# Layer 1 start of a two-layer transformer block: queries turned before the selection of keys, selection split into the first group of heads

**Profile.** The page is one execution under the profiler, slowest core; times in us unless marked ns, Lnnn a source line. Parts: engine busy times, 40 slices in busy tenths (PEclk is TensorE's granted clock), DMA queues, the critical chain, the costliest instruction groups (busy, mean ns, idle before and its releaser), DMA issues.

```text
span 1213.4 us, 29180 instructions
## 1 busy us (share of the span) xinstructions
PE 1031.1 (85%) x10030; PEld 693.5 (57%) x10030; DVE 804.4 (66%) x1978; ACT 606.3 (50%) x1758; POOL 440.2 (36%) x375
## 2 busy tenths in 40 slices
PE   1768999998788999987798999987779999985993
PEld 1444666666444767665455666755435776764652
DVE  7637576676667667676775667676785767676442
ACT  1532556555443555655533555655525565552552
POOL 3404622502334441503443351422355153230452
PEclk9888999998898999999898999999899999997997
DMA  8940000000000000000000000000030000000225
GB/s 133 231 186 9 2 2 2 2 2 19 12 1 10 1 2 2 2 2 21 11 1 10 2 2 2 2 8 15 10 104 11 2 2 2 2 19 14 73 69 165
DMA packets 44658, 35.43 MB, mean 29 GB/s; under 512 B 21857, under 2 KB 37417, under 8 KB 44481
## 3 DMA queue, kind: packets, MB, share of 16 engines
q1 hardware_dynamic: 37952, 26.97, 8.5%
q0 software_dynamic: 2272, 4.69, 1.2%
q10 hardware_dynamic: 4272, 1.70, 0.5%
HBM read 17.24 MB, written 16.45 MB: 28 GB/s over the span
## 4 chain that ended last, share of the span: by engine, by line
PE 59%; DVE 21%; issue 9%; SPq 5%; DMA 3%; ACT 1%; DVEq 1%; POOL 0%; ACTq 0%; POOLq 0%
PE bank L1412 45%; PE bank L1459 11%; DVE probT L823 3%; SPq L530 3%; DVE nmax L900 2%; DVE arena L1047 2%; SPq L534 2%; PE bank L1526 1%; DVE og L849 1%; PE bank L1520 1%; DMA results<-arena 1%; DVE x L851 1%; DMA arena<-results 1%; DVE nmax L897 1%; PE bank L1738 1%
## 5 line engine op out<-in xcount | busy, mean ns | idle before, releaser
L1274 ACT ACTIVATE prob<-bank,nmax 128x128 f32<-128x128 f32 (+3 forms) x512 | 263.3, 528 | 115.1 <-DVE nmax L900 73.2
L1412 PE MATMUL bank<-arena 32*128 32x384 f32 (+3 forms) x3328 | 268.6, 460 | 22.4 <-DVE arena L1047 22.4
L900 DVE TENSOR_REDUCE nmax<-bank 128x1 f32<-128x128 f32 (+2 forms) x384 | 171.9, 503 | 122.6 <-PE bank L1412 122.6
L1412 PEld LDWEIGHTS bank<-arena 32*128 32x128 f32 x3328 | 153.8, 192 | 107.1 <-issue 46.6
L1459 PE MATMUL bank<-cst,prob 128*128 128x128 f32 x1280 | 179.8, 283 | 29.2 <-ACT prob L1274 11.5
L1459 PEld LDWEIGHTS bank<-cst,prob 128*128 128x128 f32 x1280 | 147.9, 145 | 60.1 <-ACT prob L1274 35.7
L1230 ACT ACTIVATE probT<-bank 128x512 f32<-128x512 f32 x176 | 101.8, 599 | 154.6 <-PE bank L1459 154.6
L662 POOL TENSOR_TENSOR og<-og 128x512 f32<-128x512 f32 x16 | 20.2, 1262 | 370.7 <-DVE og L849 297.9
L823 DVE COPY probT<-bank 128x512 f32<-128x512 f32 x144 | 96.0, 683 | 23.1 <-PE bank L1459 23.1
L1412 PE MATMUL bank<-probT,arena 128*32 128x128 f32 x2560 | 88.7, 280 | 23.7 <-DVE probT L823 23.7
L1274 ACT ACTIVATION_READ_ACCUMULATOR prob<-bank,nmax 128x1 f32 x512 | 104.9, 205 | 0.0
(11 more groups left out here) (335 smaller groups left out, 1785.1 us busy)
## 6 DMA issues: line engine op xcount, KB each, us to landing
lists<-rows SPq DMA_DIRECT2D x17, 520.0 KB, 6.3
arena<-lists SPq DMA_DIRECT2D x39, 65.0 KB, 1.8
shared<-ext_dram SPq DMA_DIRECT2D x8, 256.0 KB, 10.6
arena<-results SPq DMA_DIRECT2D x8, 256.0 KB, 6.0
x_all<-x SPq DMA_DIRECT2D x5, 256.0 KB, 2.0
xs<-x_next ACTq DMA_DIRECT2D x4, 256.0 KB, 3.2
shared<-L_ffn_kernel_gating_EDF SPq DMA_DIRECT2D x8, 128.0 KB, 2.6
shared<-L_ffn_kernel_up_EDF SPq DMA_DIRECT2D x8, 128.0 KB, 2.6
```

Source lines behind the costliest of these rows:

```text
L900: ins = dve.tensor_reduce(nmax[:, r, k:k + 1], bank[r][:, c0:c0 + w], AX_X, ALU.max, negate=True)
L1274: ins = act.activation(prob[:, r, c0:c0 + w], bank[r][:, c0:c0 + w], ACT.Exp, bias=nmax[:, r, k:k + 1], accum_out=sums[:, g % 2, a, q, r:r ...
L1412: return pe.matmul(out, l, r, start=start, stop=stop, skip_group_check=True)
```

**Starting point.**

| what | value |
|---|---|
| median of 3 runs | 1215.24 us (1213.41 to 1216.95) |
| the profiled execution, its span | 1215.16 us, 1213.4 us |
| granted TensorE clock, mean | 0.951 of full speed |
| PE busy | 1031.1 us (85%) |
| DVE busy | 804.4 us (66%) |
| ACT busy | 606.3 us (50%) |
| POOL busy | 440.2 us (36%) |
| chain that ended last, by engine | PE 59%, DVE 21%, issue 9%, SPq 5% |

**Computes.**

```python
nq = _rms(x @ w_cq, g_qnorm)                       # queries: nope part, and a part that is rotated
q_rope = _rope((nq @ w_dq_rope)..., cos, sin)
gate = softmax((x @ w_gate).mean(axis=1))
ckv = _rms(x @ w_ckv, g_kvnorm)                    # k_nope and v1 of branch 1
k_rope = _rope((x @ w_krope) / N_HEAD, cos, sin)   # one rotated part for all heads
_, idx = top_k((x @ w_imp)[..., 0], KEEP)          # 32 tokens selected, in order of position
idx = sort(idx); sel = take_along_axis(x, idx)
ks, vs = sel @ w_selk, sel @ w_selv                # branch 2: the selected keys and values
kw, vw = x @ w_wink, x @ w_winv                    # branch 3
a1 = _attn(q, k1, v1, causal=True)
a2 = _attn(q, ks, vs, causal=False)
a3 = _attn(q, kw, vw, causal=True)
out = g[:, 0] * a1 + g[:, 1] * a2 + g[:, 2] * a3
```

**Modification.** In the start of layer 1, VectorE computes the RMS norm before it copies KA and KB, turns the first queries before the selection, and counts for three of the four token tiles there; the fourth count and the rest of the selection become `select`, after the first window's maxima. RANK, `onehot`, SELT, KQ, KS and ropeS move to the first group's first, second and third window. ScalarE takes the square root before it copies the score row, and also copies KRA. TensorE fills KN3, CT, QA, QB and QN ahead of KRA, KRB and V3, and eight products that nobody reads (`keep_busy`) are gone; the five ahead of XNT stay.

```diff
--- before.py
+++ after.py
@@ -106,19 +106,19 @@
 }
 
 EXTRA = {
-    "pe": {(0, 0): [("S", "SELT"), ("T0", "KQ"), ("T1", "KS")], (0, 3): [("T0", "VS")],
+    "pe": {(0, 0): [("T1", "RANK")], (0, 1): [("T2", "SELT"), ("QA", "KQ"), ("KB", "KS")], (0, 3): [("T0", "VS")],
            (3, 2): [("S", "POS")], (3, 3): [("PV", "XN")]},
-    "dve": {(0, 0): [("M1", "cSELT"), ("M3", "cKQ"), ("C0", "gate")], (0, 3): [("C0", "cVS")],
+    "dve": {(0, 0): [("M3", "select"), ("C0", "gate")], (0, 1): [("", "onehot"), ("M1", "cSELT"), ("M3", "cKQ")], (0, 3): [("C0", "cVS")],
             (1, 0): [("C0", "R5 F3")], (2, 0): [("C0", "R9 R10 F8 F11 F12")], (3, 0): [("C0", "R14 R15")], (3, 1): [("M3", "R17 R18 F13")],
             (3, 2): [("M3", "cPOS F14 F15")], (3, 3): [("C0", "F16 F17")], (3, 4): [("C3", "F18 F19")]},
-    "act": {(0, 0): [("E3", "cKS")], (1, 1): [("C1", "pexp")], (2, 1): [("C1", "wexp")], (3, 0): [("E3", "rows0 rows1")],
+    "act": {(0, 1): [("E3", "cKS")], (1, 1): [("C1", "pexp")], (2, 1): [("C1", "wexp")], (3, 0): [("E3", "rows0 rows1")],
             (3, 3): [("C1", "cXN")]},
-    "pool": {(0, 0): [("", "ropeS")], (3, 2): [("", "lists")]},
+    "pool": {(0, 2): [("", "ropeS")], (3, 2): [("", "lists")]},
 }
 START = {
-    "pe": "XNT KA KB KRA KRB KN3 V3 CT QA QB QN KN1 V1 RANK",
-    "dve": "cKA cKB cKRA ropeQ",
-    "act": "cXNT cKRB cKN3 cV3 cCT cQN cKN1 cV1",
+    "pe": "XNT KA KB KN3 CT QA QB QN KRA KRB V3 KN1 V1",
+    "dve": "cKA cKB ropeQ",
+    "act": "cXNT cKN3 cCT cQN cKRA cKRB cV3 cKN1 cV1",
     "pool": "ropeK ropeR",
 }
 END = {
@@ -180,7 +180,6 @@
 
 
 
-OPS["dve"][0, 0].insert(0, ("onehot", 0))
 USES = [k for k in in_order("pe") if k[0] != "S"]
 READ = {}
 READS = {}
@@ -900,6 +899,25 @@
                         ins = dve.tensor_reduce(nmax[:, r, k:k + 1], bank[r][:, c0:c0 + w], AX_X, ALU.max, negate=True)
                 ins.then_inc(s["max_ready"], 1)
 
+            def counts(tt, st):
+
+
+                st.link(dve.scalar_tensor_tensor(stmp[:, 0:(tt + 1) * P], srow[:, 0:(tt + 1) * P], scol[:, tt:tt + 1], earlier[:, tt, 0:(tt + 1) * P], ALU.is_equal,
+                                                 ALU.mult, accum_out=scnt[:, 0, tt:tt + 1]))
+                st.link(dve.tensor_scalar(stmp[:, :], srow[:, :], scol[:, tt:tt + 1], None, ALU.is_gt, ALU.add, accum_out=scnt[:, 1, tt:tt + 1]))
+
+            def select(st):
+
+                counts(TT - 1, st)
+                st.link(dve.tensor_tensor(scnt[:, 0, :], scnt[:, 0, :], scnt[:, 1, :], ALU.add))
+                st.link(dve.tensor_scalar(issel[:, :], scnt[:, 0, :], float(KEEP), None, ALU.is_lt))
+                st.link(dve.tensor_scalar(selbefore[:, 0:1], issel[:, 0:1], 0.0, None, ALU.mult))
+                for tt in range(1, TT):
+                    ins = dve.tensor_tensor(selbefore[:, tt:tt + 1], selbefore[:, tt - 1:tt], issel[:, tt - 1:tt], ALU.add)
+                    if tt < TT - 1:
+                        st.link(ins)
+                ins.then_inc(s["issel_ready"], 1)
+
             def turn_first_queries(b, st):
 
                 pa, pb = use(("QA", 0))[:, :], use(("QB", 0))[:, :]
@@ -986,6 +1004,8 @@
                         selected_weights(g, b, gs)
                     elif kind == "gate":
                         router(0, b, st)
+                    elif kind == "select":
+                        select(st)
                     elif kind[0] == "R":
                         router(int(kind[1:]), b, st)
                     elif kind[0] == "F":
@@ -1077,13 +1097,6 @@
                 st.link(dve.tensor_reduce(mean_col[:, 0:1], xnT[:, :], AX_X, ALU.add))
                 st.link(dve.tensor_scalar(mean_col[:, 1:2], mean_col[:, 0:1], 1.0 / S, None, ALU.mult))
                 dve.tensor_copy(mean_rep[:, :], bc(mean_col[:, 1:2], [P, P])).then_inc(s["mean_ready"], 1)
-                copies(("cKA", 0), b, st, None)
-                copies(("cKB", 0), b, st, None)
-
-                dve.wait_ge(s["gl_ready"], b + 1)
-                st.link(dve.tensor_reduce(gtmp[:, 0:1], bank[3][:, 0:3], AX_X, ALU.max))
-                dve.tensor_scalar(gtmp[:, 1:4], bank[3][:, 0:3], gtmp[:, 0:1], None, ALU.subtract).then_inc(s["gmax_ready"], 1)
-                copies(("cKRA", 0), b, st, None)
 
                 dve.wait_ge(s["ss_ready"], b + 1)
                 dve.tensor_scalar(rs[0][:, :, 0:1], rs[4][:, :, 0:1], 1.0 / QL, RMS_EPS, ALU.mult, ALU.add)
@@ -1095,32 +1108,22 @@
                     ins = dve.scalar_tensor_tensor(cn[:, tt, QL:], cat(tt)[:, QL:P], rs[4][:, tt, 1:2], gnorm[:, QL:], ALU.mult, ALU.mult)
                 ins.then_inc(s["cn_ready"], 1)
 
+                copies(("cKA", 0), b, st, None)
+                copies(("cKB", 0), b, st, None)
+                dve.wait_ge(s["gl_ready"], b + 1)
+                st.link(dve.tensor_reduce(gtmp[:, 0:1], bank[3][:, 0:3], AX_X, ALU.max))
+                dve.tensor_scalar(gtmp[:, 1:4], bank[3][:, 0:3], gtmp[:, 0:1], None, ALU.subtract).then_inc(s["gmax_ready"], 1)
                 for tt in range(TT):
                     ins = dve.tensor_copy(lg[:, tt, :], cat(tt)[:, P:])
                 ins.then_inc(s["pre_done"], 1)
 
+                turn_first_queries(b, st)
                 dve.wait_ge(s["srow_copied"], b + 1)
                 st.link(dve.tensor_tensor(stmp[:, :].rearrange("p (t n) -> p t n", t=TT), srow[:, :].rearrange("p (t n) -> p t n", t=TT),
                                           bc(ident.rearrange("p (a n) -> p a n", a=1), [P, TT, P]), ALU.mult))
                 st.link(dve.tensor_reduce(scol[:, :], stmp[:, :].rearrange("p (t n) -> p t n", t=TT), AX_X, ALU.add))
-
-                for tt in range(TT):
-                    st.link(dve.scalar_tensor_tensor(stmp[:, 0:(tt + 1) * P], srow[:, 0:(tt + 1) * P], scol[:, tt:tt + 1], earlier[:, tt, 0:(tt + 1) * P], ALU.is_equal,
-                                                     ALU.mult, accum_out=scnt[:, 0, tt:tt + 1]))
-                    ins = dve.tensor_scalar(stmp[:, :], srow[:, :], scol[:, tt:tt + 1], None, ALU.is_gt, ALU.add,
-                                            accum_out=scnt[:, 1, tt:tt + 1])
-                    st.link(ins)
-                st.link(dve.tensor_tensor(scnt[:, 0, :], scnt[:, 0, :], scnt[:, 1, :], ALU.add))
-                st.link(dve.tensor_scalar(issel[:, :], scnt[:, 0, :], float(KEEP), None, ALU.is_lt))
-
-                st.link(dve.tensor_scalar(selbefore[:, 0:1], issel[:, 0:1], 0.0, None, ALU.mult))
-                for tt in range(1, TT):
-                    ins = dve.tensor_tensor(selbefore[:, tt:tt + 1], selbefore[:, tt - 1:tt], issel[:, tt - 1:tt], ALU.add)
-                    if tt < TT - 1:
-                        st.link(ins)
-                ins.then_inc(s["issel_ready"], 1)
-
-                turn_first_queries(b, st)
+                for tt in range(TT - 1):
+                    counts(tt, st)
                 fr = Steps(dve, s["dve_front"], b * DVE_FRONT + DVE_FRONT)
                 for g in range(NG):
                     gs = Steps(dve, s["dve_group"], (b * NG + g) * DVE_GROUP)
@@ -1240,8 +1243,8 @@
                     ins = act.activation(q1(g, N_), ps, ACT.Copy, scale=SCALE)
                 elif kind in ("cKA", "cKB"):
                     ins = act.activation(raw_k[:, "AB".index(kind[2])], ps, ACT.Copy)
-                elif kind == "cKRB":
-                    ins = act.activation(raw_r(B_), ps, ACT.Copy, scale=1.0 / H1)
+                elif kind in ("cKRA", "cKRB"):
+                    ins = act.activation(raw_r("NAB".index(kind[3])), ps, ACT.Copy, scale=1.0 / H1)
                 elif kind == "cKN3":
                     ins = act.activation(kw(g, N_), ps, ACT.Copy)
                 elif kind == "cKN1":
@@ -1354,16 +1357,16 @@
                     act.activation(square[:, tt, 0:QL], src[:, 0:QL], ACT.Square, accum_out=rs[4][:, tt, 0:1])
                     ins = act.activation(square[:, tt, QL:], src[:, QL:P], ACT.Square, accum_out=rs[4][:, tt, 1:2])
                 ins.then_inc(s["ss_ready"], 1)
+                act.wait_ge(s["rms_var"], b + 1)
+                act.activation(rs[1][:, :, :], rs[0][:, :, :], ACT.Sqrt).then_inc(s["rms_std"], 1)
                 act.wait_ge(s["srow_ready"], b + 1)
                 act.activation(srow[:, :], bank[2][:, :], ACT.Copy).then_inc(s["srow_copied"], 1)
-                act.wait_ge(s["rms_var"], b + 1)
-                act.activation(rs[1][:, :, :], rs[0][:, :, :], ACT.Sqrt).then_inc(s["rms_std"], 1)
-                for key in OPS["act"]["start"][1:5]:
+                for key in OPS["act"]["start"][1:4]:
                     copies(key, b)
                 act.activation(warm[:, :], ident[:, 0:1], ACT.Exp)
                 act.wait_ge(s["gmax_ready"], b + 1)
                 act.activation(gtmp[:, 4:7], gtmp[:, 1:4], ACT.Exp).then_inc(s["gexp_ready"], 1)
-                for key in OPS["act"]["start"][5:]:
+                for key in OPS["act"]["start"][4:]:
                     copies(key, b)
 
```

(10 more changed lines are left out.)

**Estimate beforehand.** VectorE was taken to set the pace at each batch's layer 1 start. First scores 10 us earlier, second 9, less 2 to 3 moved later: net about 6.5 us a batch, 26 in four, giving 1189 us, range 1176 to 1206.

**Effect.** The edit saved 1.3% of the run time.

The changed kernel took 1199.92 us (median of 4 runs, 1199.06 to 1200.15), the kernel before, on the same chip, 1215.8 us. The ratio is 0.9871, 95% interval 0.9854 to 0.9888: faster by about 15.7 us, where 26 were forecast.

A forecast was written before the change was run, and what follows sets the result against it.

The forecast's parts named there:

- From the squares to the normalised rows: Start of layer 1, each batch: with the norm ahead of the key copies, 3.5 us, ending at 358.5 us.
- The last step of the inverse root: VectorE's norm, layer 1 start: 1.18 us beside GpSimd's key rotation, 0.16 where GpSimd is idle; the norm would precede GpSimd's keys.
- The first scores: TensorE, first window of layer 1: start about 10 us earlier in a batch, near 368 instead of 378.34 us.
- The wait named for them: Ahead of the first scores: GpSimd turns the keys in six passes, 7.6 us in all, the last wait, near 368.
- The unread products: Busy products taken out of TensorE's waits: worth nothing themselves.
- The step that failed first: VectorE turning the queries ahead of the selection, beside GpSimd's key chain: 4 to 5 us, after key copies ending at 360.
- the rank product: Ahead of the second scores: released near 377 us by the remaining 3 us of the selection, after the maxima.
- the second scores: TensorE, second window: start near 378 us instead of 386.94, 9 us earlier.
- The step that failed second: Window after the second scores' start: it carries the selected-key products, 2 to 3 us moved there.
- the way to a slower kernel: VectorE and GpSimd slow each other, TensorE stalls, its clock falls: 11 us a batch lost, 1219 us; slower had chance 0.05.

**Why the forecast was right in kind and too large in size.**

Times "into a batch" count from the copy of xnT, with which a batch's layer 1 starts.

**The main cause of the outcome.** Before, VectorE did the whole selection of keys, 9.2 us, ahead of turning the queries, and TensorE's first scores waited for both. With the queries first and the norm ahead of the key copies, the first scores start 17.7 us into a batch instead of 27.3 (mean of four batches). Most of this comes back: the second scores are 6.8 us earlier and the third only 2.4, since the rest of the selection, its rank product and the selected keys' products now stand in the first two windows. The 2.4 us make 9.6 us over four batches; 1.5 us a batch more, 6.0 in all, appear in the last group, where TensorE's clock happened to hold. Together they are 15.6 of the 15.7 us. The 6.0 us are luck: without them the time would have been about 1206 us, by this estimate, which is the upper end of the forecast's range (1176 to 1206).

Of the parts, the early norm alone, put into the kernel before, gave a ratio of 0.9956, about 5.3 us; taking out the eight unread products alone gave 1.0016 (0.9998 to 1.0035), so no gain. About 10 us are left for the turned order and the split selection together, by difference. By the traces half of that lies at the third scores (9.6 us over four batches, 4.9 with the norm alone) and half in the last group's clock, so these two bring nearer 5 us at the start. Neither was run by itself, and how they share it stays open.

**Steps that held.** From the squares to the normalised rows 3.5 us were forecast; 3.2 were measured (348.31 to 351.54 us). The last step of the inverse root, 1.18 us before beside GpSimd, took 0.17. The first scores were to start 10 us earlier: 9.75 in the second batch, 9.5 as a mean. The wait named for them held only in part: GpSimd's turned keys were to be the last. In the second batch they were ready first (360.8 us, the queries at 361.3), and TensorE came to the scores without a wait, from a product that ended at 362.0; in the first batch TensorE did wait for the keys, 0.73 us. The unread products were called worth nothing by themselves, and the kernel before without them agrees; whether they would have helped the changed kernel wasn't run.

**The step that failed first: turning the queries.** It was put at 4 to 5 us, started near 8.6 us into the batch. In the second batch it started at 10.2 and took 6.4 us (354.89 to 361.32). VectorE was free at 8.7, but the query products had no term in the sum: VectorE waited 1.54 and 0.42 us for their banks. TensorE had waited for the normalised rows and then for their copy, fell to half clock, and took 4.53 us for the six query matmul instructions; in the kernel before the same six took 2.84 us, with unread products ahead of them. And the last two steps, each with both inputs in SBUF, took 1.72 and 1.75 us beside GpSimd's rotation of the keys, against 0.69 and 0.68 before. The first multiplication of the selection, of the same kind, took 1.75; the reduction behind it took 0.69 with GpSimd just as busy, as before. In the kernel before, query products, reduction and the last two steps of turning:

```profile
365.20 0.69 DVE L1105 TENSOR_REDUCE scol<-p 128x4 f32<-128x512 f32 x1
...
365.27 2.84 PE L1412 MATMUL bank<-cT,wqk 96*128 96x512 f32 x6 [0.76 <-ACT cT L1258]
...
375.67 0.69 DVE L914 TENSOR_TENSOR arena<-arena 128x512 f32<-128x512 f32 x1
...
376.28 0.68 DVE L915 TENSOR_TENSOR arena<-arena 128x512 f32<-128x512 f32 x1
```

The rows agree with the Trainium skill, "SBUF — State Buffer", section "Who interferes with whom": a tensor_tensor with both inputs in SBUF contends with GpSimd's reads, a tensor_reduce never does.

The other batches tell the two causes apart. In the first the clock stayed full and the six took 2.84 us, and turning still took 5.9 us, with 1.66 and 1.75 for its last two steps. In the third the six took 5.48 us, and turning ended 16.6 us into the batch as in the second. So the sharing with GpSimd sets the end more than the clock does. The third batch, changed kernel: query products, the last step of turning, and the selection's multiplication, which fell between two of GpSimd's passes.

```profile
616.26 5.48 PE L1415 MATMUL bank<-cT,wqk 96*128 96x512 f32 x6 [0.76 <-ACT cT L1261]
...
622.75 1.75 DVE L933 TENSOR_TENSOR arena<-arena 128x512 f32<-128x512 f32 x1
...
624.42 0.68 DVE L1122 TENSOR_TENSOR p<-x,cst 128x512 f32<-128x512 f32 x1
```

With 0.68 us in place of 1.75 there, the second scores began 28.8 us into that batch and not 29.6, although its first scores began 1.7 us later than the second batch's: VectorE went from the counts to the maxima without a pause there, so its chain set the second scores, and not the start of the first.

In the second batch the 3 us of delay passed through the counts, the maxima and the rest of the selection to the rank product (28.7 us into the batch, 25.6 forecast), and so to the second scores: 29.6 us in, 26.6 forecast, 5.9 us earlier than before instead of 9.

**The step that failed second: what the second window gives back.** 2 to 3 us were forecast; from the second to the third scores it took 14.2 us in the second batch, against 9.9 before, 4.3 more. The moved products are 2.3 us of TensorE (0.98, 0.85 and 0.49), as forecast. Of the rest the half clock is 1.4 us: TensorE had waited 4.6 us for the first exponentials and 1.7 us for the rank product, and its second scores took 4.32 us, 1.4 more than before. It also waited 1.26 us for a copy on VectorE, where it had waited 0.40. The forecast had named this fall of the clock, but only as the way to a slower kernel, and left it out of the sum.

Two runs show that these are costs and not just lines of a trace. With the rank product behind the second scores, the third scores started 2.0 us earlier in a batch than in the changed kernel, as a mean. The time alone hid it (1198.5 us), since the clock now fell in the last group, some 160 us behind the first scores, in all four batches; with two unread products in that far wait as well the kernel took 1191.25 us, close to the 1189 that had been forecast for the change. With the 4.6 us wait filled with unread products, the third scores started 2.1 and 2.8 us earlier in the two batches where the clock then held, and 0.2 to 0.4 in the two where the rank product's wait let it fall.

**What wasn't forecast: the last group.** 1.5 us a batch of the measured gain lie some 160 us behind the first scores, where the engines do the same work. The kernel before waits 2.37 us there, the clock falls to a mean of 0.80 in three batches of four (in the other one window later), and the window takes 1.0 to 1.4 us longer; the changed kernel waits 2.38 us and keeps full clock in all four. It would be wrong to credit this to the change as something it brings, and as wrong to expect it from a fill: the kernel before with that wait filled held the clock there and was no faster (ratio 0.9996), and its trace shows the first scores at half clock in every batch. What decides in which of the waits the clock falls wasn't found. The Trainium skill, "TensorE: Matmul & The Clock Gate", section "What's actually happening", says that the monitor behind the clock runs free of the kernel, so that the moment of a change depends on the phase; the runs agree in so far as equal waits end differently in them.

**What to carry to other kernels.**

When work is moved from in front of a start to behind it, follow the second and third start too: here 9.5 us at the first became 2.4 at the third, since the moved work ended in front of the next product in TensorE's order. A product that waits for a slow chain belongs behind the scores that don't need it. And price VectorE's steps with two SBUF inputs, and tiny steps too, at GpSimd's pace wherever the new order lays them beside it.

**What the runs showed of the hardware.**

- Tiny VectorE instructions can suffer most beside GpSimd: a 128x4 step of 0.17 us took 1.20, and three 128x1 steps of 0.55 us together took 2.41.
- Filling a wait of about 2.4 us with unread products held the clock in that place in all four batches, in the kernel before and in the changed one with the rank product moved, but a fall then stood elsewhere in the loop: one window later in two batches (0.85), or at the first scores in all four (0.50), where about 1 us a batch was lost against 1.5 won. That the fill moves the fall is not shown.
- A saving of 2 us a batch that every batch's trace showed (1.5 to 2.6 us) moved the time by only about 2 us of 1200 (ratio 0.9852 after 0.9871, their intervals overlapping), as the clock now fell in the last group (0.81 in all four batches); the ratio alone would have called it worthless.
